# Rotation tables copied across partitions, K and V tiles by quarters of the features, and a last pass by blocks of 512, in a transformer layer on eight cores

### Which function is being tuned?

```python
x = _layernorm(x + _L0_attn_ref(x, Wq, Wk, Wv, Wo))           # q, k, v = x @ W; rope(q), rope(k); softmax; @ Wo
x = _layernorm(x + _L0_ffn_ref(x, wq_gate, s_gate, wq_up, s_up, wq_down, s_down))
# rope: even' = even*c - odd*s ; odd' = even*s + odd*c
# _qlinear(x, wq, scale): x @ ((wq - 128) * scale[:, None]).T
# ffn: _qlinear(silu(gate(x)) * up(x), wq_down, s_down)
```

### Which lines change?

The four rotation tables are loaded in 64 of their 128 rows, and ScalarE copies these to the other 64. The K tables keep only the columns of blocks 2 and 3, as blocks 0 and 1 use the Q tables; they are issued once x block 0 has landed. The V weights come in four loads, by quarters of the features. K tiles 4 to 7 (x block 2) and V tiles 8 to 11 run four at a time, quarter by quarter. In the last pass GpSimd multiplies 31 blocks of 512 columns instead of six rows of 2048 and seven blocks; VectorE handles a row after the second block of the next, and row 6 as a whole instead of in four blocks.

```diff
-    ck_d = din("ck", [128, S])          # sk_d alike
-    cq_d = din("cq", [128, NO])         # sq_d alike
+    ck_d = din("ck", [64, NO])
+    cq_d = din("cq", [64, NO])
...
+        def pe_kv_quarters(t, n0):
+            for n in range(n0, n0 + 4):
+                if n >= 6:
+                    t.wait_ge(kv_ev, n - 5)
+            for q in range(4):
+                for n in range(n0, n0 + 4):
+                    kind, a, tb = KV[n]
+                    if n == n0:
+                        if kind == "k":
+                            t.wait_ge(x_in[tb][q], 16)
+                        else:
+                            t.wait_ge(wv_in[q], 16)
+                    for dc in range(4 * q, 4 * q + 4):
+                        if kind == "k":
+                            mm = t.matmul(KB[n % 6][:], WK[a][:, dc * 128:(dc + 1) * 128],
+                                          XT[:, dc * 2048 + tb * 512:dc * 2048 + (tb + 1) * 512],
+                                          start=(dc == 0), stop=(dc == 15))
+                        else:
+                            mm = t.matmul(KB[n % 6][:], chunk(dc, a), WV[:, dc * 512:(dc + 1) * 512],
+                                          start=(dc == 0), stop=(dc == 15))
+                    if q == 3:
+                        mm.then_inc(kv_mm, 1)
...
-            for n in range(NROT - 4):
+            for n in range(4):
+                pe_kv(t, n)
+            pe_kv_quarters(t, 4)
+            pe_kv_quarters(t, 8)
+            for n in range(12, NROT - 4):
                 pe_kv(t, n)
...
+            a.wait_ge(tq_in, 32)
+            a.copy(CQ[64:128, :], CQ[0:64, :])
+            a.copy(SQ[64:128, :], SQ[0:64, :]).then_inc(tq_cp, 1)
             for n in range(NROT):
+                if n == 4:
+                    a.wait_ge(tk_in, 32)
+                    a.copy(CK[64:128, :], CK[0:64, :])
+                    a.copy(SK[64:128, :], SK[0:64, :]).then_inc(tk_cp, 1)
                 act_kv(a, n)
...
-            y.dma_start(CK[:], ck_d).then_inc(tk_in, 16)
-            y.dma_start(SK[:], sk_d).then_inc(tk_in, 16)
-            y.dma_start(CQ[:], cq_d).then_inc(tq_in, 16)
-            y.dma_start(SQ[:], sq_d).then_inc(tq_in, 16)
+            y.dma_start(CQ[0:64, :], cq_d).then_inc(tq_in, 16)
+            y.dma_start(SQ[0:64, :], sq_d).then_inc(tq_in, 16)
+            y.wait_ge(x_in[0][3], 16)
+            y.dma_start(CK[0:64, :], ck_d).then_inc(tk_in, 16)
+            y.dma_start(SK[0:64, :], sk_d).then_inc(tk_in, 16)
...
-            for i in range(6):
-                yi = Y[:, i * 2048:(i + 1) * 2048]
-                g.wait_ge(y_ev, 32 * LASTG + 4 * i + 4)
-                g.tensor_tensor(yi, yi, SDB[:], ALU.mult).then_inc(f_sd, 1)
-            for n in range(7):
-                ...
+            for n in range(31):
+                yb = Y[:, n * 512:(n + 1) * 512]
+                g.wait_ge(y_ev, 32 * LASTG + n + 1)
+                g.tensor_tensor(yb, yb, SDB[:, (n % 4) * 512:(n % 4 + 1) * 512], ALU.mult).then_inc(f_sd, 1)
...
-            for i in range(6):
+            for i in range(7):
                 for j in range(4):
                     dve_yadd(v, i, j)
-                if i:
-                    dve_row(v, i - 1)
+                    if j == 1 and i:
+                        dve_row(v, i - 1)
-            ...                          # eight steps n: dve_yadd, dve_row(5) at n == 1, dve_blk(n - 1), dve_stats(6) at n == 4
+            dve_yadd(v, 7, 0)
+            dve_row(v, 6)
+            dve_yadd(v, 7, 1)
+            dve_blk(v, 0)
+            dve_yadd(v, 7, 2)
+            dve_blk(v, 1)
+            dve_yadd(v, 7, 3)
+            v.wait_ge(y_ev, 32 * LASTG + 32)
+            yb = Y[:, 7 * 2048 + 1536:8 * 2048]
+            v.tensor_tensor(yb, yb, SDB[:, 1536:], ALU.mult).then_inc(f_m, 1)
+            dve_blk(v, 2)
+            dve_blk(v, 3)
+            dve_stats(v)
```

More of the change, by code:

```diff
@@ L118, in build_program @@
     sdb_d = din("sdb", [128, 2048])
-    ck_d = din("ck", [128, S])
-    sk_d = din("sk", [128, S])
-    cq_d = din("cq", [128, NO])
-    sq_d = din("sq", [128, NO])
+    ck_d = din("ck", [64, NO])
+    sk_d = din("sk", [64, NO])
+    cq_d = din("cq", [64, NO])
+    sq_d = din("sq", [64, NO])
     msk_d = din("msk", [2, 128, 256])
@@ L154, in build_program @@
         WV = at("WV", 80, [128, 8192], BF16)
-        CK = at("CK", 136, [128, S], F32)
-        SK = at("SK", 144, [128, S], F32)
+        CK = at("CK", 136, [128, NO], F32)
+        SK = at("SK", 140, [128, NO], F32)
         K32 = [at(f"K32_{i}", 152 + 2 * i, [128, 512], F32) for i in range(4)]
@@ L205, in build_program @@
         wk_in = [sem(f"wk_in{i}") for i in range(4)]
-        wv_in = sem("wv_in")
+        wv_in = [sem(f"wv_in{i}") for i in range(4)]
         tk_in = sem("tk_in")
@@ L209, in build_program @@
         m_in = sem("m_in")
+        tq_cp = sem("tq_cp")
+        tk_cp = sem("tk_cp")
         sc_in = sem("sc_in")
@@ L313, in pe_kv @@
             else:
-                t.wait_ge(wv_in, 16)
+                t.wait_ge(wv_in[3], 16)
             for dc in range(16):
@@ L689, in _ @@
                 s = 8 * i
-                if i < 6:
+                if i < 7:
                     yi = Y[:, i * 2048:(i + 1) * 2048]
@@ L696, in _ @@
                     for j in range(4):
-                        b = 4 * (i - 6) + j
-                        a.wait_ge(f_b, b + 1)
+                        a.wait_ge(f_b, j + 1)
                         a.activation(JK[:, j * 512:(j + 1) * 512],
-                                     Y[:, i * 2048 + j * 512:i * 2048 + (j + 1) * 512],
-                                     AF.Square, accum_out=BS[:, 8 + b:9 + b]).then_inc(f_sq, 1)
-                    a.wait_ge(f_q, i - 5)
+                                     Y[:, 7 * 2048 + j * 512:7 * 2048 + (j + 1) * 512],
+                                     AF.Square, accum_out=BS[:, 4 + j:5 + j]).then_inc(f_sq, 1)
+                    a.wait_ge(f_q, 1)
                 a.wait_ge(f_st, 3 * i + 3)
@@ L721, in dve_krope @@
             v.wait_ge(ks_in[r], 64 * (kn // 4 + 1))
-            v.tensor_tensor(KS[r][:], KS[r][:], SK[:, tb * 512:(tb + 1) * 512], ALU.mult)
-            v.tensor_tensor(K32[r][:], K32[r][:], CK[:, tb * 512:(tb + 1) * 512], ALU.mult).then_inc(kr_p, 1)
+            ct, st_ = (CQ, SQ) if tb < 2 else (CK, SK)
+            c0 = (tb % 2) * 512
+            v.tensor_tensor(KS[r][:], KS[r][:], st_[:, c0:c0 + 512], ALU.mult)
+            v.tensor_tensor(K32[r][:], K32[r][:], ct[:, c0:c0 + 512], ALU.mult).then_inc(kr_p, 1)
             v.wait_ge(kr_p, kn + 1)
@@ L921, in dve_row @@
             yk = Y[:, k * 2048:(k + 1) * 2048]
-            v.wait_ge(f_sd, k + 1)
+            v.wait_ge(f_sd, 4 * k + 4)
             v.wait_ge(x1_in[k % 2], 16 * (k // 2 + 1))
@@ L927, in dve_row, with dve_blk @@
             dve_moments(v, k)
[L929 to L933, removed]
+        def dve_blk(v, j):
+            yb = Y[:, 7 * 2048 + j * 512:7 * 2048 + (j + 1) * 512]
+            if j < 3:
+                v.wait_ge(f_sd, 28 + j + 1)
             else:
@@ L936, in dve_blk, with dve_stats @@
             if j == 0:
[L937 to L949, removed]
+                v.wait_ge(x1_in[1], 64)
+            v.scalar_tensor_tensor(yb, yb, 1.0, X1[1][:, j * 512:(j + 1) * 512], ALU.mult, ALU.add,
+                                   accum_out=BS[:, j:j + 1]).then_inc(f_b, 1)
+        def dve_stats(v):
+            v.wait_ge(f_b, 4)
+            v.reduce_sum(ST[:, 56:57], BS[:, 0:4], axis=mybir.AxisListType.X).then_inc(f_r, 1)
+            v.wait_ge(f_r, 8)
+            dve_moments(v, 7)
+            v.wait_ge(f_sq, 11)
+            v.reduce_sum(ST[:, 57:58], BS[:, 4:8], axis=mybir.AxisListType.X).then_inc(f_q, 1)
         @block.vector
@@ L953, in _ @@
             v.memset(VV[:].rearrange("p (c a j) -> p c a j", c=64, a=3)[:, :, 1, :], 1.0).then_inc(vone, 1)
-            v.wait_ge(tk_in, 32)
+            v.wait_ge(tq_cp, 1)
             for kn in range(16):
+                if kn == 4:
+                    v.wait_ge(tk_cp, 1)
                 dve_krope(v, kn)
-            v.wait_ge(tq_in, 32)
             dve_qev(v, 0)
@@ L1103, in _ @@
                 if n == 1:
-                    g.dma_start(WV[:], wv_d).then_inc(wv_in, 16)
+                    for q in range(4):
+                        g.dma_start(WV[:, q * 2048:(q + 1) * 2048],
+                                    wv_d[:, q * 2048:(q + 1) * 2048]).then_inc(wv_in[q], 16)
                     g.dma_start(MSK[0][:], msk_d[0]).then_inc(m_in, 16)
@@ L1108, in _ @@
                 g.dma_start(WQ[p][:], wq_d[p]).then_inc(wq_in[p], 16)
-            g.wait_ge(tq_in, 32)
+            g.wait_ge(tq_cp, 1)
             for p in range(NP):
@@ L1311 @@
             "xo": np.ascontiguousarray(x[b][own].reshape(8, 128, 2048)),
-            "ck": ck, "sk": sk,
-            "cq": np.ascontiguousarray(ck[:, :NO]), "sq": np.ascontiguousarray(sk[:, :NO]),
```

(2 more changed lines are left out.)

### Where does the old version spend its time?

One profiled execution on the slowest core, in us unless ns is written; L12 is line 12 of the kernel. 1 busy time (PEld: TensorE's weight loads), 2 busy tenths in 40 slices (PEclk: granted clock), 3 DMA queues, 4 the chain that ended last, 5 costly groups with the idle time before them and its releaser, 6 DMA issues.

```text
span 1486.9 us, 23137 instructions; the slowest of 8 cores (1480.8 to 1486.9 us)
## 1 busy us (share of the span) xinstructions
PE 1394.5 (94%) x8160; PEld 653.3 (44%) x8160; DVE 907.5 (61%) x1387; ACT 446.4 (30%) x537; POOL 202.3 (14%) x188
## 2 busy tenths in 40 slices
PE   2899989889998799999999999999999999999994
PEld 0344445445554444444444444444444444444442
DVE  0233267767675546646856867665766476647776
ACT  0121678778886611121011011101110111011146
POOL 4001132232124100000000000000000000000066
PEclk9999999999998999999999999999999999999998
DMA  9992154424213775767264365435642474336467
GB/s 186 201 155 58 29 87 86 78 49 76 58 36 65 129 186 183 184 121 134 44 105 93 59 100 99 86 57 86 113 85 57 75 124 86 57 59 119 79 213 268
DMA packets 55069, 154.76 MB, mean 104 GB/s; under 512 B 22064, under 2 KB 30512, under 8 KB 42800
## 3 DMA queue, kind: packets, MB, share of 16 engines
q0 software_dynamic: 26160, 98.71, 39.5%
q1 hardware_dynamic: 28800, 54.58, 12.0%
HBM read 218.41 MB, written 16.78 MB: 158 GB/s over the span
## 4 chain that ended last, share of the span: by engine, by line
PE 77%; DVE 7%; DMA 6%; issue 5%; ACT 3%; POOL 1%; SPq 1%; DVEq 0%; ACTq 0%; another core or an unknown queue 0%; POOLq 0%
PE PB L502 33%; PE PB L569 18%; PE PQ L405 4%; PE OB L393 4%; PE OA L393 4%; DMA XT<-x 3%; PE KB L323 3%; PE KB L320 3%; PE SC L367 3%; ACT ER L646 2%; DMA RAW<-wgu 1%; PE PB L549 1%; ACT XN L661 1%; PE KB L342 1%; PE PB L528 1%
## 5 line engine op out<-in xcount | busy, mean ns | idle before, releaser
L502 PE MATMUL PB<-XV,VS 128*128 128x512 bf16 x1680 | 377.3, 379 | 0.6 <-DVE TD L879 0.6
L646 ACT ACTIVATE ER<-SC 128x1024 bf16<-128x1024 f32 x272 | 272.7, 1024 | 77.0 <-PE SC L369 73.3
L502 PEld LDWEIGHTS PB<-XV,VS 128*128 128x128 bf16 x1680 | 164.2, 98 | 199.3 <-issue 1.5
L569 PE MATMUL PB<-WD,At 128*128 128x512 bf16 x1156 | 251.5, 379 | 0.0
L569 PEld LDWEIGHTS PB<-WD,At 128*128 128x128 bf16 x1156 | 113.2, 98 | 136.3
L393 PE MATMUL OB<-ER,VV 64*128 64x512 bf16 (+7 forms) x768 | 157.1, 324 | 17.0 <-DVE ER L754 8.9
L393 PE MATMUL OA<-ER,VV 64*128 64x512 bf16 (+7 forms) x768 | 157.1, 324 | 14.2 <-DVE ER L754 6.5
L676 ACT COPY TS<-PB 128x512 f32<-128x512 f32 x42 | 24.2, 577 | 475.7 <-PE PB L502 475.7
L502 PE MATMUL PB<-XV,RAW 128*128 128x512 bf16 x672 | 158.7, 379 | 0.0
L817 DVE TENSOR_TENSOR VS<-RAW 128x1024 bf16<-128x1024 bf16 x210 | 139.2, 683 | 5.5 <-DVE RAW L807 5.2
L1022 DVE TENSOR_TENSOR Y<-PB,Y 128x512 f32<-128x512 f32 x128 | 87.6, 689 | 72.5 <-PE PB L569 66.4
(11 more groups left out here) (120 smaller groups left out, 1412.0 us busy)
## 6 DMA issues: line engine op xcount, KB each, us to landing
RAW<-wgu POOLq DMA_DIRECT2D x44, 1024.0 KB, 9.5
WD<-wd POOLq DMA_DIRECT2D x14, 1024.0 KB, 15.3
XT<-x POOLq DMA_DIRECT2D x16, 512.0 KB, 55.6
WQ<-wq POOLq DMA_DIRECT2D x16, 512.0 KB, 6.9
QS<-Q SPq DMA_DIRECT2D x64, 128.0 KB, 5.1
WO<-wo POOLq DMA_DIRECT2D x32, 256.0 KB, 8.3
XR<-xo SPq DMA_DIRECT2D x8, 1024.0 KB, 5.3
x<-XR SPq DMA_DIRECT2D x8, 1024.0 KB, 4.6
```

The source lines that it names most:

```text
L502: mm = t.matmul(PB[bk + b][:], w, XV[xi][:, dc * 512:(dc + 1) * 512], start=(first and dc == 0), stop=(dc == 7), skip_group_check=True)
L569: mm = t.matmul(bank[:], At[:, s * NO + i * 128:s * NO + (i + 1) * 128], pe_wd(g, j, s), start=(s == 0), stop=(s == G2 - 1))
L646: a.activation(ER[:, er:er + 1024], SC[u % 2][:], AF.Exp, bias=np.float32(EXPB), scale=np.float32(0.125)).then_inc(expd, 1)
```

### How long did it take before?

| what | value |
|---|---|
| median, lowest, highest of three runs | 1490.18, 1489.12, 1532.96 us |
| profiled execution: its time / its span | 1488.49 / 1486.9 us |
| spans of the eight cores | 1480.8 to 1486.9 us |
| PE busy / DVE / ACT / POOL | 1394.5 (94%) / 907.5 (61%) / 446.4 (30%) / 202.3 (14%) us |
| idle of the K matmuls (L320), of it for x | 32.7, 31.3 us |

### Faster or slower?

New time over old: 0.9958, so close to no change.

| | before | after |
|---|---|---|
| runs | 11 | 11 |
| median, lowest of all runs | 1490.54, 1488.2 us | 1485.78, 1481.96 us |
| ratio of the times, 95% interval | | 0.9958 (0.9945 to 0.9971) |
| profiled execution: slowest core's span, mean of the eight | 1486.9, 1484.1 us | 1483.2, 1477.5 us |
| first matmul, mean of the eight cores | 22.7 us | 13.9 us |

The ratio leaves out runs in which one die was at a clearly lower clock; 0.42% of 1490.5 us is 6.3 us (4.3 to 8.2). The mean of the eight spans tells the same, 1484.1 - 1477.5 = 6.6 us: 6.1 at the start, 1.8 in the last pass, and 1.3 given back in between.

The account below looks back on a forecast made before the run. Loads were taken to bound the kernel up to about 84 us. From 1490.54 us, 8.5 us kept at the start and 0 in the last pass gave 1482 us, range 1476 to 1488.

Parts of the forecast that it names:

- the loads bound the start, and 2 MB less bring them forward by 7 us: Start, up to about 84 us: tables shrink from 3 MB to 1 MB, every later arrival comes about 7 us earlier.
- block 1 takes back most of the 17 us by which the V tiles were to end earlier: Start: V tiles end near 66.5 instead of 83.8 us, but TensorE then idles for block 1, landing near 77.
- the 52 matmuls behind block 1's last arrival take 11.2 us: Start, K and V tiles after x block 1 lands: 52 matmuls, 11.2 us, ending at 88 instead of 97.8 us.
- 8.5 us instead of 9.8: Gain taken for the start: 8 us kept if block 1 lands a little later; 8.5 taken.
- the last pass changes nothing, within 2 us: Last pass, to the kernel's end: gain put at 0, from 2 us earlier to 2 later.
- GpSimd already keeps TensorE's pace: Last pass before the change: GpSimd takes 6.44 us a row against TensorE's 6.9, so finer steps gain no lead.
- it would end slower if each of 31 blocks took GpSimd 2.3 us: Last pass, slower case: GpSimd falls 17 us behind TensorE, kernel about 1496 us; slower by over 2% given 0.03.

### Why was the prediction right or wrong?

**The main cause.** The kernel is 6.3 us faster (4.3 to 8.2) because the rotation tables stand in the load queues as 1 MB instead of 3 MB, half of it behind x block 0. With the tables changed alone, the first Q matmul came at 118.9 us (mean of the cores) against 124.9 before and 118.7 with everything, and the time was 0.9962 of before (0.9945 to 0.9979). The K and V tiles by quarters, alone, moved nothing (0.9997, 0.9982 to 1.0013), and the last pass alone, 1.8 us shorter where it acts, moved the time by less than the runs resolve (0.9987, 0.9973 to 1.0001). No run separates the smaller tables from the later issue of two of them; but these two have landed by 34 us, so the order alone can't bring forward what lands behind them.

**That the loads bound the start, and 2 MB less bring them forward by 7 us: right, a little large.** The last quarter of x block 1, which the K tiles 12 to 15 need, came at 77.9 us instead of 83.8, the latter seen where only the quarters were changed: 5.9 us. The first matmul even came 8.8 us earlier (13.9 instead of 22.7, means of the cores): all four tables had been in flight in front of it.

**That block 1 takes back most of the 17 us by which the V tiles were to end earlier: right.** The V tiles ended at 67.5 us where 66.5 was forecast, and TensorE then had only groups of four matmuls to do until block 1's last quarter. The strongest proof is the opposite case. When block 1's four K tiles ran by quarters too, TensorE did not idle there, the first Q matmul came at 110.1 us instead of 118.7 (means of the cores), and the kernel took 1474.5 us, 0.9889 of before (0.9872 to 0.9907). So the quarters are worth over 8 us, but only when no step that still waits for its loads runs by whole tiles. What the prediction did not say is that the quarters of block 2 and V were then worth nothing at all: it summed both parts to 17 us and let block 1 cut the sum, where with the tables alone block 1's tiles ended at 90.9 us, against 90.8 with everything.

**That the 52 matmuls behind block 1's last arrival take 11.2 us: the step that failed.** They took 12.95 (77.88 to 90.83 on core 0), since the granted clock was 0.50 from 74 to 80 us and 0.65 to 82. In the ten microseconds before, TensorE had waited for x for almost six, between groups of four matmuls. The prediction priced the 52 at 0.216 us each, from rows in which TensorE came straight from other work. Of the 2.8 us between the forecast end of these tiles (88) and the measured one (90.8) the clock is 1.7; the rest is mostly the last quarter, which came at 77.9 where 77 was forecast. The prediction had taken 8.5 us instead of 9.8 to allow for a late block 1, and that covers the arrival; what misses between 8.5 and the 6.8 kept on this core (6.1 on the mean) is the size of the clock's part. It is also what the quarters lost: at full clock the tiles would have ended near 89.1 (77.9 + 11.2, an estimate), 1.8 us before the 90.9 of the tables alone. The Trainium skill, in "TensorE: Matmul & The Clock Gate", section "Part 1: The HAM clock gate (the "warmup" mystery)", says that "the default state is throttled, and activity releases the throttle"; the trace agrees, with 0.50 in the waits and 1.00 from 82 us on. The row before the change had shown it too: 52 matmuls from 56.26 us took 12.88 us at a mean clock of 0.88, where at full clock they take 11.2; it was hidden there by the wait for the V weights, which came at 69.98.

**That the last pass changes nothing, within 2 us: inside these bounds, but the argument was wrong.** It saved 1.8 us, alone and in the whole change. The argument was that GpSimd already keeps TensorE's pace, so that finer steps gain no lead. But pace is not lag. In the kernel before, the last row handled whole was scaled in one 6.44 us step, and VectorE waited 2.72 us for it; in blocks the same row's residual waited 1.02 us and was done 0.4 to 2.2 us earlier against TensorE's last matmul (two cores read). From there to the end both kernels take 22.4 to 23.0 us.

**That it would end slower if each of 31 blocks took GpSimd 2.3 us: did not come.** They took 1.75 us on the mean of a row, against 1.73 of TensorE for a block. The 2.3 us were half of a pair that took 4.55 us before the change, read as the price of every block beside a busy VectorE; the pair was one block of 1.27 and one of 3.32 us that ran into VectorE's residual, and a row has one of the latter and three of the former. The coupled loop of VectorE and GpSimd came out at 7.27 us a row instead of 6.90, a loss of 0.37 a row and not 2.2.

**The sum.** 1482 was forecast, 0.9958 of 1490.5 is 1484.2. By the means of the cores: 2.4 us too much at the start, 1.8 too little at the end, and 1.3 us given back between the two, half in attention, half in the output product and the first norm; the feed-forward part took 812.5 us in both. The misses at the start and in the last pass have opposite signs, so it is in part luck that the sum is closer than its terms. Attention (first score matmul to first output-product matmul) took 353 to 363 us on the eight cores of one execution, against 355 to 361 before, 352 to 363 with the last pass changed alone and 355 to 367 with the tables changed alone; the slowest core, not the mean, sets the time. Whether the change has a part in this scatter is open; no run separates it.

### What carries over to other kernels?

When a start is bound by loads in a queue, count the bytes in front of the last tile that gates, and take away or put behind it what is used late; splitting work to follow arrivals paid here only when every gated step on the way was split, since one whole-tile step waits for its last byte and hands the lead back. Price work behind a wait at the clock that the wait leaves, not at the clock of dense rows. For a pass of two coupled engines ask for both its pace and its lag behind the engine that feeds it, and read single instructions: the mean of two can hide one that ran free and one that waited.

### What did the runs show of the hardware?

In the last pass VectorE's residual with sum and GpSimd's multiply, all of whose tensors are in SBUF, hold each other up, and who starts first decides which of them pays. GpSimd's multiply of 128x2048 f32 took 4.51 us with no residual beside it and 6.44 us when a residual had started 0.2 us before. Its blocks of 128x512 took 1.27 us, and 3.32 us when a residual was running. The residual of 128x2048 took 2.28 us where it started first, and 3.2 us where it started 0.2 us into a block of GpSimd's (once in the kernel before, and for every row after). The numbers fit one of the two working at a time: 0.2 us into a block of 1.27, 1.05 us are left to wait, and 2.28 + 1.05 is 3.3 against the 3.2 measured. The finer pieces themselves cost little, 4 x 1.27 = 5.1 us against 4.51 for a row. VectorE's additions, which read one operand from PSUM, kept their 0.69 us before the change whether GpSimd was at work or not.

Loads of f32 that land as bf16 moved 4 MB of source in 13.7 us in the kernel before (from block 2's last quarter to the V weights). In the kernel after, behind block 1's last quarter, 4 MB of x and 2 MB of Q weights (6.29e6 bytes) came in the 20 us to 98 us, where core 0's DMA share falls from 0.88 to 0.08: 0.31e6 bytes/us or 0.31 TB/s for a core, with all eight loading. The Trainium skill, in "HBM Reference", section "Specifications (TRN2)", gives about 358 GB/s for each core; this kernel's loads stayed below that.
